# The down weights of four experts laid as 128 and 48 rows in place of 96 and 80

## The edit

The first part of the 176 down rows now takes 128 partitions and the second 48. The 48 rows of the first two experts of a group lie in partitions 0 to 47, those of the other two in partitions 64 to 111 at the same columns, so the second part takes half the columns per partition. It is loaded by two transfers of 48 partitions with 2 KB each, where it was one of 80 partitions with 4 KB each. The transposes of the hidden values give 128 and 48 rows, ScalarE copies the 48 rows in two halves, and the matmuls of the second part contract over 48 rows. The ring's place is 512 columns smaller.

```diff
-IA, IB = 96, 80
+IA, IB = 128, 48
+HALF = PER // 2
...
-        SLOT = 2 * PER * DC * INTER + 2 * PER * D
+        SLOT = 2 * PER * DC * INTER + PER * D + HALF * D
...
-            wb = base[0:IB, 2 * n + PER * D:SLOT].rearrange("p (j d) -> p j d", j=PER)
+            wb = base[:, 2 * n + PER * D:SLOT].rearrange("p (j d) -> p j d", j=HALF)
...
-                sp.dma_start(wb.rearrange("p j d -> p (j d)"),
-                             w_down_b[bass.ds(g, 1)].rearrange("g p n -> (g p) n")).then_inc(in_wd[u], 16)
+                for i in range(2):
+                    sp.dma_start(wb[64 * i:64 * i + IB].rearrange("p j d -> p (j d)"),
+                                 w_down_b[bass.ds(g, 1), :, HALF * D * i:HALF * D * (i + 1)].rearrange("g p n -> (g p) n")).then_inc(in_wd[u], 16)
...
-                    nc.scalar.activation(hid_tb, ht_bank[0:IB, P:2 * P], ACT.Copy).then_inc(hid_t_ready, 1)
+                    for i in range(2):
+                        last = nc.scalar.activation(hid_tb[64 * i:64 * i + IB, 64 * i:64 * i + 64],
+                                                    ht_bank[0:IB, P + 64 * i:P + 64 * i + 64], ACT.Copy)
+                    last.then_inc(hid_t_ready, 1)
...
-                    for i, (hid, w) in enumerate(((hid_ta, wa), (hid_tb, wb))):
-                        for j in range(PER):
-                            last = mm(y_bank[CAP * j:CAP * (j + 1), 0:D], hid[:, CAP * j:CAP * (j + 1)], w[:, j, :],
-                                      start=(i == 0), stop=(i == 1))
+                    for j in range(PER):
+                        mm(y_bank[CAP * j:CAP * (j + 1), 0:D], hid_ta[:, CAP * j:CAP * (j + 1)], wa[:, j, :],
+                           start=True, stop=False)
+                    for j in range(PER):
+                        at = slice(64 * (j // HALF), 64 * (j // HALF) + IB)
+                        last = mm(y_bank[CAP * j:CAP * (j + 1), 0:D], hid_tb[at, CAP * j:CAP * (j + 1)],
+                                  wb[at, j % HALF, :], start=False, stop=True)
```

More of the change, by code:

```diff
@@ L171, in bass_adaln_attention_moe @@
         hid_x = area[:, 3808:3984]
-        hid_ta = area[0:IA, 3984:4112]
-        hid_tb = area[0:IB, 4112:4240]
+        hid_ta = area[:, 3984:4112]
+        hid_tb = area[:, 4112:4240]
         gb_all = area[:, 4240:5264].rearrange("p (b d) -> p b d", b=BATCH)
@@ L1594, in fill, with fill_down @@
                 return 32 * (g // RING + 1)
+            def fill_down(g):
+                return 48 * (g // RING + 1)
             for u in range(PEELED):
@@ L1601, in _ @@
                     pe.wait_ge(post_free, post_base(BATCH - 1) + len(AT_END))
-                group_step(u, u, ends=u > 0, back=u > 2, count=gathered(u), fills=fill(u), ended=fill(u - 1))
+                group_step(u, u, ends=u > 0, back=u > 2, count=gathered(u), fills=fill(u), ended=fill_down(u - 1))
             with pe.Fori(0, ROUNDS) as k:
@@ L1606, in _ @@
                     group_step(RING * k + g, g % RING, count=16 * (RING // ROW_BUFS) * k + gathered(g),
-                               fills=32 * k + fill(g), ended=32 * k + fill(g - 1))
-            group_step(GROUPS, GROUPS % RING, rows=False, ended=fill(GROUPS - 1))
+                               fills=32 * k + fill(g), ended=48 * k + fill_down(g - 1))
+            group_step(GROUPS, GROUPS % RING, rows=False, ended=fill_down(GROUPS - 1))
             even, odd = (GROUPS - 2) % 2, (GROUPS - 1) % 2
```

## The computation

```python
E, K, H, I = (64, 6, 256, 176)
CAP = 32
buf = jnp.zeros((E, CAP + 1, H), x.dtype).at[flat_i, slot].set(x[token_ids])
g = jnp.einsum('ech,ehi->eci', buf, w_gate)
u = jnp.einsum('ech,ehi->eci', buf, w_up)
y = jnp.einsum('eci,eih->ech', jax.nn.silu(g) * u, w_down)
out_slots = y[flat_i, slot] * (flat_w * valid)[:, None]
```

## The kernel as it stood

| what | before |
|---|---|
| median of 3 runs | 423.67 us (422.88 to 425.21) |
| profiled execution, its own span | 425.5 us |
| TensorE matmul busy | 369.4 us (87%) |
| VectorE busy | 279.4 us (66%) |
| ScalarE busy | 192.5 us (45%) |
| transfers on the main queue, share of 16 DMA engines | 40.1% of the span |
| transfers on the chain that ended last | 21% of the span |

### Its profile

How to read it: one execution, slowest core, us unless ns; L and a number is a source line. 1 busy time by engine, 2 the same in 40 slices (tenths; PEclk the granted TensorE clock), 3 DMA queues, 4 the chain that set the end, 5 groups by cost and what they waited for, 6 DMA issues and landing times.

```text
span 425.5 us, 7599 instructions
## 1 busy us (share of the span) xinstructions
PE 369.4 (87%) x2629; PEld 303.5 (71%) x2629; DVE 279.4 (66%) x582; ACT 192.5 (45%) x544; POOL 167.0 (39%) x140
## 2 busy tenths in 40 slices
PE   4489989899889999999999989999759999777685
PEld 3477678687788899877899877988634766544364
DVE  2969788968986766987776896784873434311325
ACT  2267776344665625667734568641103233211120
POOL 2856863424853415666242588220035121000002
PEclk9989999999999999999999998999998999968889
DMA  7980001000000010000001005997957999999942
GB/s 248 387 287 3 2 0 52 0 2 0 4 31 2 0 52 0 0 31 0 0 0 49 2 0 197 280 317 228 290 153 276 329 276 261 263 261 252 244 97 99
DMA packets 19602, 52.90 MB, mean 124 GB/s; under 512 B 2580, under 2 KB 9332, under 8 KB 19576
## 3 DMA queue, kind: packets, MB, share of 16 engines
q1 hardware_dynamic: 18536, 49.61, 40.1%
q0 software_dynamic: 768, 2.62, 2.1%
q10 hardware_dynamic: 272, 0.33, 0.2%
HBM read 50.18 MB, written 2.38 MB: 124 GB/s over the span
## 4 chain that ended last, share of the span: by engine, by line
PE 38%; DVE 22%; DMA 21%; issue 9%; ACT 5%; POOL 2%; SPq 2%; DVEq 0%; POOLq 0%; ACTq 0%
PE bank L1339 8%; DMA slot_a<-in_w_up 7%; DMA rotation<-in_w_down_b 7%; PE bank L1324 6%; PE bank L1269 5%; PE bank L1297 3%; PE bank L1577 3%; DVE nmax L829 3%; DMA mod_s<-mod_d 3%; ACT area L577 3%; PE bank L1536 2%; DMA rows_d<-row_s 2%; PE bank L1313 2%; DVE area L816 2%; PE bank L1358 1%
## 5 line engine op out<-in xcount | busy, mean ns | idle before, releaser
L468 POOL TENSOR_TENSOR rotation<-rotation 128x512 f32<-128x512 f32 x40 | 56.1, 1406 | 63.4 <-ACT rotation L554 63.3
L1269 PE MATMUL bank<-h_cur,weights 128*128 128x256 f32 x480 | 69.8, 301 | 8.6 <-DVE h_cur L768 4.7
L1269 PEld LDWEIGHTS bank<-h_cur,weights 128*128 128x128 f32 x480 | 63.8, 202 | 14.2 <-DVE h_cur L768 5.1
L577 ACT ACTIVATE area<-bank,nmax 128x128 f32<-128x128 f32 (+1 forms) x128 | 52.3, 422 | 33.1 <-DVE nmax L829 33.0
L480 POOL TENSOR_TENSOR area<-area,rinv 128x512 f32<-128x512 f32 x32 | 36.7, 1168 | 44.8 <-DVE rinv L835 44.8
L1339 PE MATMUL bank<-weights,split_s 128*128 128x256 f32 x384 | 50.3, 286 | 1.5 <-DVE split_s L857 1.3
L1339 PEld LDWEIGHTS bank<-weights,split_s 128*128 128x128 f32 x384 | 47.3, 191 | 3.3 <-issue 2.6
L553 ACT ACTIVATE rotation<-bank 64x512 f32<-64x512 f32 x40 | 23.8, 596 | 41.8 <-DVE area L816 41.3
L1174 DVE SCALAR_TENSOR_TENSOR area<-area,bank 128x176 f32<-128x176 f32 x16 | 5.4, 338 | 55.2 <-ACT area L697 55.2
L1324 PE MATMUL bank<-mixing 128*128 128x512 f32 x144 | 37.3, 403 | 0.3 <-DVE mixing L851 0.3
L1536 PE MATMUL bank<-split_s 128*128 128x256 f32 x256 | 37.3, 303 | 0.0
(11 more groups left out here) (149 smaller groups left out, 639.0 us busy)
## 6 DMA issues: line engine op xcount, KB each, us to landing
slots<-in_w_gate SPq DMA_DIRECT2D x11, 704.0 KB, 12.7
slots<-in_w_up SPq DMA_DIRECT2D x11, 704.0 KB, 16.8
slots<-in_w_down_a SPq DMA_DIRECT2D x11, 384.0 KB, 14.4
slots<-in_w_down_b SPq DMA_DIRECT2D x11, 320.0 KB, 19.0
rotation<-in_w_gate SPq DMA_DIRECT2D x3, 704.0 KB, 13.1
rotation<-in_w_up SPq DMA_DIRECT2D x3, 704.0 KB, 17.4
slots<-in_wq SPq DMA_DIRECT2D x4, 512.0 KB, 10.1
slots<-in_wo SPq DMA_DIRECT2D x4, 512.0 KB, 10.5
```

The lines of the kernel that those rows point to most:

```text
L468: nc.gpsimd.tensor_tensor(swap_s[:, r % 2], swap_s[:, r % 2], sin.unsqueeze(1).to_broadcast([P, 2, SEQ]), ALU.mult).then_inc(sin_done, 1)
L577: last = nc.scalar.activation(dst[:, g % 2, h, :], scores[:, n * w:(n + 1) * w], ACT.Exp, bias=nmax[:, g % 2, col:col + 1], accum_out=psum ...
L1269: last = mm(dst[:, i * SEQ:(i + 1) * SEQ], by_feature(k)[:, u, c, h * HD:(h + 1) * HD], h_cur[:, v, c, :], start=(c == u == v == 0), stop= ...
```

## A guess before measuring

Weight transfers were taken to bound the kernel where the change acts: 10 us saved over ten groups and about 3 us on the modulation row, 13 us off 423.7, gave 411 us, range 403 to 421.

## On the chip

The kernel now needs 4.4% less time.

The kernel took 402.58 us (median of 4 runs, 401.74 to 404.32) where the one before took 423.27 us (4 runs too); the ratio is 0.956, 95% interval 0.946 to 0.965. In the later batches 19 of 27 runs of the kernel before (up to 438 us), and 5 of 10 of each of the two kernels whose down transfers are cut at partition 64, were over 1.5% above the fastest of their kernel in the batch, and the comparisons leave them out.

What follows compares the result with a forecast made beforehand.

Steps and rivals of the forecast that it cites:

- Weight transfers bound the expert steps: Chain from 343 to 412 us: two weight transfers, some 30 us each from issue to landing; TensorE's step took 4.68 us.
- The slow microseconds are those of the down rows, because these fill only part of the partitions: Weight queue: 433 GB/s for gate and up over 128 partitions, 201 GB/s for down rows of 96 and 80 partitions.
- One microsecond that falls to the down rows moved 201 GB/s: Weight queue, DMA engines busy throughout: 201 GB/s read as the down rows' rate, so their 0.72 MB take 3.4 us.
- A group saves 0.8 us on its down rows and 0.2 us by engines that no longer lag: 1.0 us: Down transfers of each group: 2.6 in place of 3.4 us, and 1.0 us saved with what lagging engines hold up.
- the fast microsecond: Weight queue before the change: a microsecond of gate and up, which fill 128 partitions, at 433 GB/s.
- Two transfers of 48 partitions run at 150 GB/s and take 1.3 us: Second down part of a group: the 0.20 MB left beside the full transfer, at 150 GB/s, take 1.3 us more.
- The case against the change: Two 48-partition transfers run at 100 GB/s and hold up others; second part 2.0 us, end at 428 us; slower 0.06.
- The rows of 2 KB: Second down part: 2 KB rows shouldn't cost much, as early weights, also in 2 KB rows, reached 387 GB/s.
- Ten groups inside the bound stretch, and TensorE off the path: Expert stretch: ten groups save 10 us; added copy and 48-row matmuls hidden, TensorE needing 4.68 us against the transfers' 8.4.
- The modulation row lands 3 us earlier: Modulation row queued behind the first four groups, 10.97 us on the chain: lands about 3 us earlier.

## Looking back

### Why the prediction was right, and where it was too small

The main cause: transfers that fill only part of the 128 partitions run slowly and slow the others in the queue. With nothing but the two down transfers of the kernel before filled up to 128 partitions, all matmuls as before and 15% more bytes for a group, the kernel took 400.8 us, ratio 0.938. The change does nearly the same with no extra bytes: 73% of the down bytes go to 128 partitions, and the kernel took 402.58 us.

- *Weight transfers bound the expert steps.* Right. The chain of the kernel before waited twice for about 30 us on them, and that of the kernel after not at all.
- *The slow microseconds are those of the down rows, because these fill only part of the partitions.* Right as to the cause. With both down transfers filled up, 4 KB packets took 163 ns where they had taken 289. With the 128 rows of the changed kernel loaded as 64 and 64 the gain was gone (ratio 0.997 to the kernel before), so it's what a single transfer fills that counts; whether by the partitions it reaches or by the number of its rows wasn't separated. The Trainium skill, page "SBUF — State Buffer", section "Door 1: The DMA port swizzle", says that the rate goes by how many of 16 ports the partitions reach, and that 0 to 63 reach only 8. The trace agrees for these, as 4 KB packets took 272 ns with the 128 rows in two halves and 182 ns in one transfer. By the table of the same section partitions 0 to 95 reach all 16 ports, and yet filling up the 96 rows alone brought 414.8 us against 419.7 and 421.9; so the reach isn't all that sets the price.
- *One microsecond that falls to the down rows moved 201 GB/s.* Read too simply. Of the packets that start in it, 27 are down rows of 4 KB, and 16 are gate rows of the next group with 5.5 KB, which took 479 ns each. The microsecond before it, with 62 down packets and one gate packet, moved 260 GB/s:

```profile
266.00:267.00 1.00, 1.00 (x11) 1.00 (x10) 0.62 (x2) 0.83 (x2) 0.30 (x1) 1.00 1.01 260
```

- *A group saves 0.8 us on its down rows and 0.2 us by engines that no longer lag: 1.0 us.* This is the term that was too small. By the mean packet in the loaded stretch the down rows went from 3.2 to 2.1 us, 1.1 saved, but gate and up went from 5.0 to 4.2 us, another 0.9 where 0.2 was forecast, though their transfers are the same. (Both are somewhat high, as the profiled execution of the kernel before was a long one; measured from the kernels with cut transfers, which take the same time, they are 0.7 to 0.9 and 0.6 to 0.7.) Their packets had taken 315 ns among slow neighbours and took 260 after the change, and 220 with no narrow transfer left. The forecast took the fast microsecond, in which nearly all packets were of gate and up, as the rate of gate and up everywhere, and so gave the slow ones to the down rows alone. A sign of it was in the sum: 1.44 MB at 433 and 0.72 MB at 201 GB/s are 6.9 us, and the stretch took 8.4. There is a slip besides: 0.72 MB at 201 GB/s are 3.6 us and not 3.4.
- *Two transfers of 48 partitions run at 150 GB/s and take 1.3 us.* Too pessimistic, and no row stood behind the rate: their 2 KB packets took 110 ns, so 96 of them over 16 engines are 0.66 us. The case against the change, 100 GB/s and an end at 428 us, didn't come. The rows of 2 KB were cheap, as forecast.
- *Ten groups inside the bound stretch, and TensorE off the path.* Half right. At 2.0 us a group ten groups give 20 us, and the expert stretch of the profiled executions did shrink by 20.7, but that the two agree so well is partly luck, since the new length is set by TensorE: sixteen steps of 4.81 us are 77 of the 78.2 us, and TensorE was busy for 38 of 38 us. The transfers were close behind, with the last weight packet in at 387.3 us (413.0 before) and the last matmuls that read it from 391.7 us on. So the matmuls and the step, said to be off the path, are the path now, and the 0.13 us by which the step grew cost about 2 us in sixteen.
- *The modulation row lands 3 us earlier.* It landed about 4 us earlier (6.8 us after its issue, where it had been 11.0), but that was worth only 1.8 us, since the chain then went over TensorE's last output product: VectorE began to use the attention output of the last row at 292.35 us, had been 294.11. That the first gate and up product still started 3.2 us earlier, near the forecast, is luck: the store of the routed rows took 7.50 in place of 8.88 us, and the gather 0.1 us less. Why the store was faster wasn't tested; with both down transfers filled up it took 7.55.

The forecast was 13 us off, to 411 us; 20.7 came off the medians. Direction and cause held, the saving was too small by a third and more, and 402.58 lies just under the lower end of the range of 403 to 421.

### What to carry to other kernels

Where a queue of loads sets the pace, lay the tiles so that every large transfer fills 128 partitions, and where a contraction doesn't divide, take 128 and a small rest; even rows that nobody reads can be cheaper than a narrow transfer. Judge this by the rate of the whole queue: a narrow transfer slows the wide ones beside it. And when rates of fast and slow microseconds don't add up to the measured length of the stretch, size the saving by the stretch.

### What the runs showed of the hardware that was not expected

- More bytes took less time, with both down transfers filled up by rows that no matmul reads: 1.05 MB of down rows over 128 partitions cost 2.6 us of packet time for a group, 0.72 MB over 96 and 80 cost 3.2.
- The packets of unchanged transfers went from 315 to 220 ns when their neighbours in the queue filled all partitions. What is shared was not isolated.
- Cutting a transfer at partition 64 doesn't help: with 128 rows as 64 and 64, or 96 and 80 as 64 and 32 and 64 and 16, the time was that of the kernel before (ratios 0.997 and 1.005). The Trainium skill, page "SBUF — State Buffer", section "Can I just issue two DMAs to hit both halves?", says that two such transfers serialize. The run with 64 and 64 rows agrees. For 48 and 48 rows of 2 KB against 48 rows of 4 KB in one half, two transfers were the better by 6 us (402.6 and 409.0).
- The eight matmuls over 48 rows took 0.57 us where the eight over 128 rows before them took 0.43, in the chain of the kernel after:

```profile
334.61 0.43 PE bank L1576 x8
335.04 0.57 PE bank L1580 x8
```

All sixteen took 0.87 us before, so this is the 0.13 us for each step, 2 us in sixteen. It was the same with all four experts at partition 0. In the last step, where the 128-row matmuls come right behind the 128x128 ones of the add-back and not behind the gate and up product of their own shape, they took 0.57 us too, so the time seems to go with the change of shape and not with the 48 rows:

```profile
391.09 0.57 PE bank L1576 x8
391.66 0.57 PE bank L1580 x8
```

The Trainium skill, page "TensorEngine Tiling (Array Packing)", section "Key Properties", says that a change of the tiling mode drains the engine. The numbers fit, but no run here isolated it.
